# Order of the first input loads in a fused embedding, attention and feed-forward block on one core

**Profile.** The page is one execution under the profiler, slowest core; times in us unless marked ns, Lnnn a source line. Parts: engine busy times, 40 slices in busy tenths (PEclk is TensorE's granted clock), DMA queues, the critical chain, the costliest instruction groups (busy, mean ns, idle before and its releaser), DMA issues.

```text
span 132.8 us, 2251 instructions
## 1 busy us (share of the span) xinstructions
PE 127.5 (96%) x838; PEld 113.3 (85%) x838; DVE 106.6 (80%) x252; ACT 66.9 (50%) x98; POOL 48.5 (37%) x65
## 2 busy tenths in 40 slices
PE   6969999999999999999999999999999999999991
PEld 6946888887888898999997688888798999999991
DVE  0059989898979789985999989999899869995621
ACT  3000486996996725850132575888656445650000
POOL 1006030019210132995303198048994890020000
PEclk9999999999999999999999999999999999999999
DMA  4999991000000000000000000000001101112122
GB/s 145 299 374 401 422 386 36 0 2 0 0 0 0 7 0 0 0 5 0 0 0 0 0 2 0 5 0 0 5 2 40 40 0 44 40 40 79 49 74 79
DMA packets 4300, 8.55 MB, mean 64 GB/s; under 512 B 577, under 2 KB 2625, under 8 KB 4033
## 3 DMA queue, kind: packets, MB, share of 16 engines
q1 hardware_dynamic: 4288, 8.41, 17.5%
HBM read 6.83 MB, written 1.57 MB: 63 GB/s over the span
## 4 chain that ended last, share of the span: by engine, by line
PE 90%; DMA 6%; SPq 2%; DVE 0%; issue 0%; DVEq 0%
PE psum L417 25%; PE psum L448 19%; PE psum L423 10%; PE psum L516 8%; PE psum L517 8%; DMA embed<-embed_in 6%; PE psum L487 6%; PE psum L545 4%; PE psum L433 4%; PE psum L464 3%; PE psum L468 2%; SPq L378 1%; PE psum L642 1%; SPq L381 1%; DVE h L1013 0%
## 5 line engine op out<-in xcount | busy, mean ns | idle before, releaser
L417 PE MATMUL psum<-down_sign,gT_hi 128*128 128x256 f32 x96 | 23.6, 286 | 0.0
L417 PE MATMUL psum<-down_sign,gT_lo 128*128 128x256 f32 x96 | 23.3, 283 | 0.0
L516 PE MATMUL psum<-up_sign,x2T_hi 128*128 128x512 f32 x48 | 19.6, 408 | 0.0
L718 ACT ACTIVATE gT_hi<-psum,columns 128x512 fp32r<-128x512 f32 x24 | 15.1, 688 | 8.1 <-PE psum L423 8.1
L517 PE MATMUL psum<-up_sign,x2T_low 128*128 128x512 f32 x48 | 18.8, 392 | 0.0
L417 PEld LDWEIGHTS psum<-down_sign,gT_lo 128*128 128x128 f32 x96 | 18.4, 191 | 0.1
L417 PEld LDWEIGHTS psum<-down_sign,gT_hi 128*128 128x128 f32 x96 | 18.3, 191 | 0.1
L1005 DVE SCALAR_TENSOR_TENSOR gT_lo<-psum,columns,gT_hi 128x512 fp32r<-128x512 f32 x24 | 16.8, 742 | 1.9 <-ACT gT_hi L718 1.9
L713 ACT ACTIVATE g<-psum 128x1024 f32<-128x1024 f32 x12 | 12.3, 1028 | 10.0 <-PE psum L517 8.7
L805 POOL TENSOR_TENSOR norm_rstd<-norm_var,minus_half 128x4 f32<-128x4 f32 x6 | 6.3, 1049 | 27.6 <-DVE norm_var L892 27.6
L688 ACT ACTIVATE act_qkv<-psum,bn_shift,bn_slope 128x512 f32<-128x512 f32 x18 | 12.7, 786 | 5.1 <-DVE bn_shift L951 5.1
(11 more groups left out here) (91 smaller groups left out, 258.7 us busy)
## 6 DMA issues: line engine op xcount, KB each, us to landing
embed<-embed_in SPq DMA_DIRECT2D x6, 384.0 KB, 7.5
out<-h SPq DMA_DIRECT2D x12, 128.0 KB, 1.7
h<-text_in SPq DMA_DIRECT2D x2, 512.0 KB, 6.9
w_up<-w_up_in SPq DMA_DIRECT2D x1, 1024.0 KB, 10.1
w_down<-w_down_in SPq DMA_DIRECT2D x1, 1024.0 KB, 12.1
w_qkv<-w_qkv_in SPq DMA_DIRECT2D x1, 512.0 KB, 8.9
w_qkv<-w_qkv_in SPq DMA_DIRECT2D x1, 256.0 KB, 8.3
w_proj<-w_proj_in SPq DMA_DIRECT2D x1, 256.0 KB, 12.3
```

Of the source, the lines that this page charges most:

```text
L417: last = pe.matmul(dst, stationary, moving, start=(i == 0), stop=(i == len(pairs) - 1))
L516: pe.matmul(bank, x2T_hi[:, k, at], w, start=(k == 0), stop=False)
L718: act.activation(gT_hi[s % 2][:, c, :], full(("gT", c, order[s])), ACT.Copy, scale=ln_w[:, c:c + 1])\
```

**Starting point.**

| | before |
|---|---|
| time, median of 3 runs | 134.45 us |
| profiled execution, its own time | 134.57 us |
| profiled execution, span | 132.8 us |
| TensorE matmuls busy | 127.5 us (96%) |
| VectorE busy | 106.6 us (80%) |
| ScalarE busy | 66.9 us (50%) |
| GpSimd busy | 48.5 us (37%) |
| granted TensorE clock | 1.0 of full |

**Computes.**

```
h = patches(x) @ W                       # (8, 64, 768) @ (768, 256)
h = concat([h, txt], axis=1)             # (8, 192, 256)
h = h + attention(layernorm(h))          # per-feature batch norm and sigmoid on q, k, v
h = h + feed_forward(layernorm(h))       # absmean-ternary weights, gelu, layer norm
```

**Change tried.** The third embedding chunk is issued ahead of the first text group, and the fourth chunk and `squares` are issued ahead of the second text group. The same loads are made, with the same sizes, and nothing else in the program differs.

```diff
             load_embed(0)
             load_embed(1)
+            load_embed(2)
             load_text(0)
-            load_embed(2)
-            load_text(1)
             load_embed(3)
             sp.dma_start(squares[:, :], squares_in).then_inc(identity_loaded, 16)
+            load_text(1)
             load_embed(4)
             load_embed(5)
             sp.dma_start(w_qkv[:, :, 0:DIM], w_qkv_in[:, :, 0:DIM]).then_inc(w_v_loaded, 16)
```

**After the run.** The kernel now needs 1.2% more time.

| | before | after |
|---|---|---|
| time, median | 134.50 us (4 runs) | 137.24 us (4 runs) |
| lowest to highest | 134.19 to 134.64 us | 135.26 to 137.40 us |
| profiled execution, its own time | 134.57 us | 137.09 us |
| profiled execution, span | 132.8 us | 135.3 us |
| mean granted TensorE clock of that execution | 1.0 | 0.987 |

The kernel became slower: the ratio to before is 1.0118, 95% interval 1.0077 to 1.0160. The four executions took 137.09, 137.39, 135.26 and 137.40 us at mean granted clocks of 0.987, 0.987, 0.999 and 0.985; the ratio counts only 137.09 and 135.26, since the other two lie too far above the fastest to be counted as undisturbed, so it understates the typical execution. The fastest of them, 135.26 us, lies above the slowest execution before, 134.64 us. The times stand at two levels, and the mean granted clock goes with them.

The account below looks back on a forecast made before the run. TensorE was taken to set the end, its transposes waiting on VectorE's normalising behind the second text group. About 1.4 us of delay gave 134.45 + 1.4 = 135.85 us; predicted 135.8 us, range 135.2 to 136.4.

Parts of the forecast that it names:

- The forecast cause: Second text group lands later, VectorE normalises at 13.4 instead of 11.99 us, TensorE's transposes wait: about 1.4 us later.
- chunk 2's wait: TensorE's 1.24 us wait goes as chunk 2 lands near 7.6 us; waits are gathered before and between the transposes.
- nothing later absorbs the delay: Behind the transposes and chunk 4, no later wait of TensorE absorbs the about 1.4 us.
- The term for the landing: Second text group's load, behind chunk 3 (1.04 us) and squares (0.35 us): lands at 10.20 + 1.39 = 11.6 us.

Follow-up runs that it names:

- second set of runs: The changed kernel run once more, no edit against the kernel after: 135.67 us, ratio 1.0105 (1.0068 to 1.0142), four executions from 135.60 to 135.98 us.

**Why the prediction was right, and where it was not.**

The forecast was a slower kernel, 135.8 us against 134.45, by this chain: the loads of chunk 3 (the fourth embedding chunk) and of squares (the identity matrix that the transposes need) go ahead of the second text group, that group lands later, VectorE normalises nothing before it has that group's statistics, and TensorE's transposes of the normalised tokens wait. The products for v follow behind them.

What was measured has two causes. The profiled execution is 2.5 us longer in span (135.3 against 132.8 us): 0.84 us because the second text group lands later and normalising with it, which was forecast, and 1.65 us because TensorE's clock then falls to half, which was not. At a full clock only the first is left, 1.05 us at the medians of a second set of runs.

**The forecast cause holds.** The later landing of the second text group makes the kernel slower. Moving only chunk 3 and squares ahead of it gave a ratio of 1.0105, as much as the whole change gave in that second set (1.0105, 135.67 against 134.62 us); moving only chunk 2 gave 1.0022 (0.9999 to 1.0046). Normalising began 1.80 us behind that landing after the change, as it did before (1.79 us), and the first v product came 6.27 to 6.29 us behind the start of normalising in every trace with a full clock there and chunk 3 computed in its old place.

**That chunk 2's wait goes and gains nothing holds.** The wait of 1.24 us in front of chunk 2 vanished, chunks 0 to 3 ended at 11.42 us (4.10 + 7.32; 11.9 us was forecast) instead of 13.2 us, and TensorE then waited 1.97 us for VectorE. There was nothing to gain in the kernel before either, though its chain of work runs through the load of an embedding chunk: the first group's transposes ended 2.20 us behind the start of normalising (13.07 + 1.12 against 11.99 us), and so they did after the change at a full clock (13.55 + 1.64 against 12.99 us). So normalising set their end in both. Before the change it did so by only about 0.1 us, an estimate: the eight transposes took 1.12 us there, and 1.04 us where nothing holds them.

**That nothing later absorbs the delay holds.** From the first v product to the end all eight traces take 114.5 us.

**The term for the landing was too large.** It was forecast to be 1.39 us later, from 1.04 us between two landings and 0.35 us for squares by size; it was 0.83 us later in the profile of the change, and 0.99 us later in a further one. With it normalising began at 12.83 to 12.99 us, not at 13.4. The step took the gap between two landings for the time of a load's bytes, as if each load ended before the next moved. By the bytes moved it is not so: before the change, 276 GB/s over 10.20 us are 2.82 MB, of which only 2.23 MB belong to the second text group and the loads ahead of it, so about 0.6 MB of later loads had already moved when it landed. The Trainium skill, "DMA: Bandwidth & Descriptors", section "Two DMAs through the same engine are not ordered", says that descriptors of one queue of one DMA engine start in order but are pipelined; the 0.6 MB are in line with it. But the overlap does not account for the smaller delay: after the change it was still about 0.5 MB (297 GB/s over 11.03 us are 3.28 MB, of which 2.75 MB belong to that group and the loads ahead of it). More had moved by the same moment instead, 2.93 against 2.82 MB at 10.20 us; why is open.

**A term was missing: TensorE's clock.** By the forecast's own figures TensorE would be idle from 11.9 us to the first normalised tile at about 13.75 us (13.4 + 0.35), about 1.9 us, and it priced this as waiting alone. In three of the first four executions the granted clock fell (means of 0.985 to 0.987), in the profiled one to 0.50 of full, from 14.2 to 17.7 us by its stretches. The first v product came 7.93 us behind the start of normalising instead of 6.28: 1.65 us for the slow stretch. With the 0.84 us of later normalising this is the 2.5 us of the spans.

**That the number came close is in part luck.** The times stand at two levels: 135.26 us in the first set and 135.60 to 135.98 us in the second with the clock at full, and 137.09 to 137.40 us with the fall. The forecast of 135.8 us lies in the upper part of the first level, with a landing term 0.4 to 0.6 us above the two profiles; the median of the first four executions, 137.24 us, lies above the whole range of 135.2 to 136.4 us, because the clock term is absent. In the profile the two errors cancel at one place: chunk 4 was forecast to start near 15.4 us and started at 15.38, normalising about 0.6 us earlier than forecast and the transposes, at the slow clock, as much slower (2.21 us for the eight, against 1.64 us at a full clock).

**That the idle time brings the fall is shown by a pair.** With chunk 3 computed behind the transposes, which lengthens the idle time to 2.9 us, the mean clock was 0.988 or less in five executions of five; with ten products of constants put into the same idle time it was full in five of seven, and the profiled one of the two others still had 1.82 us of idle time. The opposite reading, that running the chunks without a pause brings the fall, would have had it the other way round. These are twelve executions, so the shares are rough. For the change itself the cause is carried over from this pair: with four such products put into its idle time no execution of four fell, but beside them none of four without the products fell either.

**Why the second set of runs kept its clock is argued, not shown.** In the one execution profiled there the idle time was only 0.87 us, because the first chunks ran at the slow pace (634 instead of 379 ns each) until about 6.5 us and so ended 1.26 us later. When the clock first rises differs between executions of one kernel. The Trainium skill, "TensorE: Matmul & The Clock Gate", section "What's actually happening", says that the number of slow first products varies from run to run; these two traces agree, with products at 379 ns from 4.1 us on in one. What sets the moment was not tried, nor whether it is the chip or the execution. In the profiles, idle stretches of 1.24 us (the kernel before) and 0.87 us (here) had no fall behind them, and those of 1.82, 1.97 and 2.87 us had one.

**What to carry to other kernels.**

Before a load is moved forward for the engine that waits longest, follow every load that it overtakes to its own consumer: here the wait for chunk 2 was the longest on TensorE and worth nothing, while the overtaken text group fed the chain that set the end, and nothing later took the delay up. When the sum of a forecast gathers several short waits of TensorE into one long one, price the clock behind it too. If such idle time can't be removed, products whose result is not used can fill it: in one pair they brought the falls from five of five executions to two of seven, and in the changed kernel at a full clock they cost nothing that can be seen (135.68 against 135.67 us). Where times of one kernel stand at two levels, read the mean granted clock of each execution before the ratio.

**What the runs showed of the hardware.**

- A single idle stretch of 1.82 or 1.97 us was followed, about 1 us after TensorE had begun again, by 3.4 us at 1.2 GHz; its cost on the path was 1.65 us in the kernel after. With 2.87 us the clock stood at 1.2 GHz almost 0.3 us before TensorE began again. The kernel before, idle for 1.24 us in its profile, kept a mean granted clock of 0.998 or more in all 22 executions beside the experiments.
- The clock column shows 1.00 in the first microseconds whatever the pace. The same 128x256 product took 634 ns there in some executions and 379 ns in others; the duration is what tells.
- A slow start can cost nothing: of two executions of the changed kernel, the one whose chunks started slowly lost 1.20 us on them (8.52 against 7.32 us), all of it off the path, had 1.1 us less idle time, kept its clock, and was 1.5 us shorter in span (133.8 against 135.3 us).
